# Sharing the last column adds of each part between VectorE and GpSimd, with moved parts and earlier first loads, in a normalised graph layer on eight cores

## The chip, the cores and the metric

The program runs on the 8 cores of one Trainium2 chip. Each core has five engines with instruction queues of their own: TensorE (PE; its weight loads are listed as PEld), VectorE (DVE), ScalarE (ACT), GpSimd (POOL) and SyncE (SP). An engine takes its queue strictly in order, and an instruction that waits holds up all behind it. In this program the odd cores (1, 3, 5, 7) are the workers. The even cores run a small filler program: one fill of a buffer, then 20 passes of ScalarE over it.

The metric is the device time of the slowest core in microseconds, given as the median of several runs.

## The reference, cut to what matters

```python
def _layernorm(x, axis=-1, eps=1e-05):
    ...
def _L0_gnn_ref(x, adj, W, b):
    deg = adj.sum(axis=1)
    dis = (deg + 1e-08) ** (-0.5)
    a_norm = dis[:, None] * adj * dis[None, :]
    h = a_norm @ x
    return h @ W.T + b
h = jnp.maximum(_layernorm(x, axis=-1), 0.0)
x = x + _L0_gnn_ref(h, adj, L0_gnn_W, L0_gnn_b)
```

`x` is 8192 x 256 and `adj` 8192 x 8192, all float32; `W` is 256 x 256. The degree of every node (a row sum of `adj`) is needed before that node's row of `h` can be scaled by `dis` and multiplied.

## The kernel before

Each worker computes 2048 rows of the result, its own rows: 16 tiles of 128 rows, in four quarters of four tiles. It needs the degrees of all 64 tiles.

**The 48 tiles of others.** Their rows of `adj` are streamed whole (4.2 MB a tile). A tile comes in three row loads (`row_sb<-rows`, 1.4 MB each; R16.1 below is the second load of tile 16) into three slots of `row_sb`. Of each load ACT sums one half (L557) and DVE the other (L619). SP issues the next load into a slot only when both halves have been summed (`load_rows`). DVE adds the pieces (`degree`, L624), POOL takes the power (`power`, L754), ACT scales the normalised rows of `x` (L563), and only then PE can multiply the tile (L482).

**The chunks.** PE multiplies the transposed columns of `adj` that belong to the own rows. They come in 128 chunks of 512 KB (`at<-turned`): 2 tiles x 4 own tiles (512 columns each) or 4 tiles x 2 own tiles (256 columns each). They are held in 36 slots of `at` until PE has used them and they have been added up.

**The own degrees.** The degree of an own tile is a column sum over all chunks, so POOL adds each chunk to `at_sum` tile by tile (`add_chunk`, L744), each add waiting for the one before. This is done in six parts of own tiles, `PARTS = ((0, 4), (4, 4), (8, 2), (10, 2), (12, 2), (14, 2))`. When the last chunk of part e is added, DVE turns it (`own_degrees(e)`): a transpose (L675), a reduce (L679), 16 small copies (L685), a reduce (L691). Then POOL takes the power (L771), ACT scales the own rows (L587), and PE may multiply the own tiles of the part.

**The order.** All queues are sorted by hand-set steps. Step n is the time at which tile n of the others streams; row load n.0 stands at n + 0.17, n.1 at n + 0.5, n.2 at n + 0.83, and the sum on DVE of its half at n + 0.33, n + 0.67 and n + 1. `PART_BEGINS` and `PART_ENDS` spread the chunks of a part that are not loaded beside their own rows over a stretch of steps. `own_degrees(e)` stands `TURN_LAG` behind the last chunk of the part. After step 39 only rows of tiles 39 to 47 are streamed.

**The end.** Tiles 44 to 47 are handled late: their `hW` (rows of `h` times `W`) is made at the start, and their products (`late_products`, L525) come last, after the products of all other tiles, the evictions (`evict`) and the product with `W` (`times_w`, L512). Then DVE adds the `x` rows (L732), loaded into `x_back` and given the bias on POOL (L750), and SP stores them.

## Time and profile before

| what | value |
|---|---|
| median of 3 runs (lowest to highest) | 699.43 us (699.34 to 699.83) |
| the profiled execution's own time | 699.12 us |
| span of its slowest core (core 5) | 697.7 us |
| spans of the other workers | 696.5, 696.5, 696.8 us |
| spans of the filler cores | 666.4 to 666.6 us |
| busy share on core 5 | PE 75%, POOL 56%, DVE 52%, ACT 35% |
| bytes moved by core 5 | 282.10 MB, 404 GB/s over the span |

The time of an execution is 1.4 us above the span of its slowest core (699.12 against 697.7). All rows below are of core 5. An engine's idle time matters only where something on the way to the end waits for it.

### The profile page before, as it was taken

The numbers are of one execution on the slowest core, as the hardware profiler recorded it, in microseconds if no ns is written. First come the engines' busy times: TensorE is split into PE (matmuls) and PEld (weight loads), VectorE is DVE, ScalarE is ACT, GpSimd is POOL, SyncE is SP. The second block draws the span as 40 slices with busy tenths as digits, with TensorE's granted clock in tenths as the row PEclk, the third lists the DMA queues.
The fourth block names the chain that finished last, engine by engine and source line by source line (L and its number), as shares of the span: only waits on it lengthen the run. The fifth ranks groups of instructions, "written<-read, shape, count | busy, mean of one in ns | idle before, by whom it ended". The sixth has DMA issues, their size and how long they took to land.

```text
span 697.7 us, 6474 instructions; the slowest of 8 cores (666.4 to 697.7 us)
## 1 busy us (share of the span) xinstructions
PE 522.9 (75%) x1280; PEld 259.0 (37%) x1280; DVE 361.2 (52%) x548; ACT 241.8 (35%) x369; POOL 392.2 (56%) x386
## 2 busy tenths in 40 slices
PE   1849555455546967787477677899699999999997
PEld 0413222122212423232133232344244546666786
DVE  4546543345337555443444644755467565654653
ACT  2334331222133343332333323432234333444650
POOL 3643558899985424648576575458876664100005
PEclk9988886766768989789976799999899999999999
DMA  8999999999998999999999999999999999899994
GB/s 311 423 419 424 421 417 418 422 418 419 416 422 328 415 423 423 419 420 421 419 424 421 419 419 421 367 411 418 420 420 418 400 418 390 351 426 425 427 414 166
DMA packets 45687, 282.10 MB, mean 404 GB/s; under 512 B 5072, under 2 KB 5200, under 8 KB 27344
## 3 DMA queue, kind: packets, MB, share of 16 engines
q1 hardware_dynamic: 42768, 276.45, 96.0%
q10 hardware_dynamic: 2880, 5.24, 2.0%
q8 instruction: 11, 0.18, 0.1%
q14 instruction: 28, 0.23, 0.1%
HBM read 279.58 MB, written 2.10 MB: 404 GB/s over the span
## 4 chain that ended last, share of the span: by engine, by line
DMA 57%; POOL 15%; DVE 12%; PE 7%; issue 6%; SPq 1%; ACT 0%; POOLq 0%; DVEq 0%; ACTq 0%
DMA row_sb<-rows 45%; POOL at_sum L744 15%; DMA at<-turned 11%; DVE sums L619 8%; PE acc L525 3%; PE acc L512 2%; DVE parts L685 2%; PE acc L482 2%; DVE at L732 1%; DMA xs<-x_others 0%; POOL rstd L760 0%; PE acc L506 0%; DVE blocks L675 0%; DVE folded L679 0%; DVE xs L644 0%
## 5 line engine op out<-in xcount | busy, mean ns | idle before, releaser
L482 PE MATMUL acc<-at,xs 128*128 128x512 f32 (+1 forms) x752 | 357.9, 636 | 146.9 <-ACT xs L563 146.9
L744 POOL TENSOR_TENSOR at_sum<-at_sum,at 128x512 f32<-128x512 f32 (+1 forms) x282 | 324.8, 1152 | 100.4 <-DMA at<-turned 69.4
L619 DVE TENSOR_REDUCE sums<-row_sb 128x1 f32<-128x1368 f32 x143 | 224.7, 1574 | 288.0 <-DMA row_sb<-rows 288.0
L482 PEld LDWEIGHTS acc<-at,xs 128*128 128x128 f32 x752 | 158.0, 214 | 342.9 <-issue 340.3
L557 ACT ACTIVATE row_sb<-row_sb 128x1368 f32<-128x1368 f32 x143 | 191.6, 1340 | 265.0 <-DMA row_sb<-rows 264.6
L482 PE MATMUL acc<-at,hd_own 128*128 128x512 f32 (+1 forms) x280 | 107.9, 538 | 9.3 <-ACT hd_own L587 9.3
L754 POOL TENSOR_TENSOR dis<-dis,mhalf 128x1 f32<-128x1 f32 x48 | 26.5, 553 | 111.0 <-DVE dis L624 111.0
L482 PEld LDWEIGHTS acc<-at,hd_own 128*128 128x128 f32 x280 | 53.5, 192 | 62.6 <-issue 60.7
L563 ACT ACTIVATE xs<-xs,dis 128x256 f32<-128x256 f32 x44 | 22.4, 510 | 128.0 <-POOL dis L754 128.0
L760 POOL TENSOR_TENSOR rstd<-vare,mhalf 128x2 f32<-128x2 f32 x24 | 17.0, 708 | 56.5 <-DVE vare L639 56.5
L644 DVE TENSOR_SCALAR xs<-xs,mv,rstd 128x256 f32<-128x256 f32 x48 | 45.1, 972 | 2.9 <-POOL rstd L760 2.9
L525 PE MATMUL acc<-hW,at 128*128 128x256 f32 x128 | 27.8, 379 | 0.0
L557 ACT ACTIVATION_READ_ACCUMULATOR row_sb<-row_sb 128x1 f32 x143 | 26.7, 187 | 0.0
L525 PEld LDWEIGHTS acc<-hW,at 128*128 128x128 f32 x128 | 24.3, 190 | 3.3
L685 DVE COPY parts<-folded 32x2 f32<-32x2 f32 (+1 forms) x96 | 21.7, 226 | 3.4
L632 DVE BATCH_NORM_STATS2 stats<-xs 128x6 f32<-128x256 f32 x48 | 17.8, 414 | 5.4 <-DMA xs<-x_others 5.4
L587 ACT ACTIVATE hd_own<-hd_own,dis_own 128x256 f32<-128x256 f32 x16 | 7.1, 499 | 27.8 <-POOL dis_own L771 27.8
L771 POOL TENSOR_TENSOR dis_own<-dege_own,mhalf 128x2 f32<-128x2 f32 (+1 forms) x6 | 5.0, 836 | 19.5 <-DVE dege_own L691 19.5
L512 PE MATMUL acc<-blocks,at 128*128 128x256 f32 x48 | 13.2, 396 | 0.0
L663 DVE TENSOR_SCALAR hd_own<-hd_own,own_mv,own_rstd 128x256 f32<-128x256 f32 x16 | 11.0, 733 | 0.7 <-POOL own_rstd L764 0.7
L732 DVE SCALAR_TENSOR_TENSOR at<-acc,dis_own,at 128x256 f32<-128x256 f32 x16 | 6.9, 479 | 8.2 <-PE acc L525 8.2
L624 DVE TENSOR_REDUCE dis<-sums 128x1 f32<-128x11 f32 x48 | 7.9, 165 | 5.8 <-DVE sums L619 0.9
(44 smaller groups left out, 114.1 us busy)
## 6 DMA issues: line engine op xcount, KB each, us to landing
row_sb<-rows SPq DMA_DIRECT2D x96, 1368.0 KB, 11.3
at<-turned SPq DMA_DIRECT2D x126, 512.0 KB, 13.9
row_sb<-rows SPq DMA_DIRECT2D x47, 1360.0 KB, 12.0
xs<-x_others ACTq DMA_DIRECT2D x20, 256.0 KB, 7.9
hd_own<-x_own SPq DMA_DIRECT2D x4, 512.0 KB, 13.4
at<-x_own SPq DMA_DIRECT2D x4, 512.0 KB, 12.1
out<-at SPq DMA_DIRECT2D x8, 256.0 KB, 2.1
xs<-x_others SPq DMA_DIRECT2D x4, 256.0 KB, 3.5
```

The source lines that it names most:

```text
L482: last = pe.matmul(acc[h][a][:, at_column:at_column + T * CHUNKS[c][5]], scaled[:, h * T:(h + 1) * T], chunk_tile(c, j), start=(k == FIRST ...
L512: pe.matmul(acc[g][a][:, j * FD:(j + 1) * FD], agg(h, a)[:, m * T:(m + 1) * T], wT[:, h, :], start=False, stop=False)
L525: last = pe.matmul(acc[g][a][:, j * FD:(j + 1) * FD], chunk_tile(c, t - CHUNKS[c][2])[:, at_column:at_column + T], hW[:, i, :], start=Fals ...
L557: nc.scalar.activation(row_piece(q), row_piece(q), ACT.Copy, accum_out=row_sum(q)).then_inc(act_summed, 1)
L563: nc.scalar.activation(hd(n), hd(n), ACT.Relu, scale=dis[:, n:n + 1]).then_inc(hd_ready, 1)
L619: nc.vector.tensor_reduce(row_sum(q), row_piece(q), AX_X, ALU.add).then_inc(dve_summed, 1)
L632: nc.vector.bn_stats(stats[:, j, :], xs[:, g % GROUP_SLOTS, j, :]).then_inc(stats_done, 1)
L644: nc.vector.tensor_scalar(hd(n), hd(n), mv[:, i % 2, j, 0:1], rstd[:, i % 2, j:j + 1], ALU.subtract, ALU.mult).then_inc(x_normed, 1)
L685: nc.vector.tensor_copy(parts[to * QUADRANT:(to + 1) * QUADRANT, first:first + count, of], folded[of * QUADRANT:(of + 1) * QUADRANT, 0:QUA ...
L744: nc.gpsimd.tensor_tensor(columns, columns, chunk_tile(c, j), ALU.add).then_inc(chunk_added, 1)
L754: nc.gpsimd.tensor_tensor(dis[:, n:n + 1], dis[:, n:n + 1], mhalf[:, 0:1], ALU.pow).then_inc(dis_ready, 1)
L760: nc.gpsimd.tensor_tensor(rstd[:, g % 2, :], vare[:, :], mhalf[:, 0:GROUP], ALU.pow).then_inc(rstd_ready, 1)
```

## The change

1. Of the last 16 chunks of parts 0 and 1, and the last 8 of parts 2 to 5, those that are as wide as the part are "shared": POOL adds the first half of the chunk and DVE the second (512 columns), into the buffer `blocks`. That makes 16, 15, 5, 5, 4 and 3 shared chunks. The first shared chunk of a part is a copy, the others adds. DVE takes them at the chunk's step + 0.3.
2. Before the turn DVE adds `blocks` to `at_sum` ("joins": one instruction of 512 columns for parts 0 and 1, two of 256 columns for the others).
3. The parts begin and end elsewhere, and the turns have lags of their own. The last chunks of the six parts stand at steps 16.9, 28.9, 33.1, 34.3, 36.7 and 38.8 (before: 12.5, 28.9, 33.1, 34.8, 37.3, 39.0), the turns at 17.4, 29.3, 33.3, 34.6, 37.1 and 39.5 (before: 12.8, 29.2, 33.4, 35.1, 37.6, 39.3).
4. The first five loads of SP (four groups of `x`, and `wT`) are issued ahead of the branch on the core's number, by all cores; the filler cores wait for them.
5. Small moves: `x` groups 0.2 steps earlier, evictions 0.1 later in the queues, the `x_back` loads at step 46.5 instead of 48.5, that is ahead of the last row loads R46.1 to R47.4.

```diff
-PART_BEGINS = (7.0, 18.3, 31.3, 33.1, 34.5, 37.4)
-PART_ENDS = (12.5, 28.8, 32.9, 34.8, 36.9, 39.0)
+PART_BEGINS = (15.7, 20.2, 30.9, 32.6, 35.5, 36.7)
+PART_ENDS = (16.9, 28.8, 32.8, 34.3, 36.7, 38.8)
...
+SHARE = (16, 16, 8, 8, 8, 8)
+SHARE_LAG = 0.3
...
+    SHARED_OF.append([chunk for chunk in (_rest + _held)[max(0, len(_rest + _held) - SHARE[_e]):] if chunk[4] == _count])
...
-TURN_LAG, POWER_LAG, SCALE_LAG, PRODUCT_LAG = 0.3, 0.4, 0.5, 0.4
+TURN_LAG = (0.5, 0.4, 0.2, 0.3, 0.4, 0.7)
+POWER_LAG, SCALE_LAG, PRODUCT_LAG = 0.1, 0.2, 0.2
+TURN_STEP = [step + lag for step, lag in zip(PART_STEP, TURN_LAG)]
...
-X_AHEAD = 2.3
+X_AHEAD = 2.5
...
-EVICT_STEP = [44.7 + 0.1 * i for i in range(QUARTERS)]
-BACK_STEP = [48.5 + 0.1 * i for i in range(QUARTERS)]
+EVICT_STEP = [44.8 + 0.1 * i for i in range(QUARTERS)]
+BACK_STEP = [46.5 + 0.1 * i for i in range(QUARTERS)]
...
+    + [(min(max([CHUNKS[c][0] + SHARE_LAG] + [TURN_STEP[e - 1] + 0.01] * (e > 0)), TURN_STEP[e] - 0.01), 8, "add", k)
+       for k, (c, e) in enumerate(zip(SHARED, SHARED_PART))]
...
+        for i in range(GROUP_SLOTS):
+            nc.sync.dma_start(xs[:, i], x_others[i]).then_inc(x_loaded[i], 16)
+            if i == LATE_GROUPS - 1:
+                nc.sync.dma_start(wT, w_turned).then_inc(w_loaded, 16)
 
         number = nc.partition_id()
...
+            def add_half(k):
+                c, e = SHARED[k], SHARED_PART[k]
+                wait_for_chunk(dve, c)
+                half = slot(AT_SLOT[c])[:, BANK:2 * BANK]
+                if k == 0 or SHARED_PART[k - 1] != e:
+
+                    if e == 0:
+                        dve.wait_ge(late_done, LATE)
+                    else:
+                        dve.wait_ge(quadrants_folded, e)
+                    nc.vector.tensor_copy(blocks[:, :], half).then_inc(half_added, 1)
+                else:
+                    dve.wait_ge(half_added, k)
+                    nc.vector.tensor_tensor(blocks[:, :], blocks[:, :], half, ALU.add).then_inc(half_added, 1)
+
             def own_degrees(e):
 
 
                 first, count = PARTS[e]
                 dve.wait_ge(chunk_added, ADDED[PART_LAST[e] + 1])
...
+                if e in SHARED_PART:
+                    dve.wait_ge(half_added, max(k for k, of in enumerate(SHARED_PART) if of == e) + 1)
+                    columns = at_sum[:, T * first:T * (first + count)]
+                    for i in range(QUARTER_TILES // count):
+                        if i:
+                            dve.wait_ge(halves_joined, JOINS[e] + i)
+                        nc.vector.tensor_tensor(columns, columns, blocks[:, T * count * i:T * count * (i + 1)], ALU.add
+                                                ).then_inc(halves_joined, 1)
...
-                for j in range(tiles):
+                for j in range(tiles // 2 if c in SHARED else tiles):
                     pool.wait_ge(chunk_added, ADDED[c] + j)
                     nc.gpsimd.tensor_tensor(columns, columns, chunk_tile(c, j), ALU.add).then_inc(chunk_added, 1)
```

## Rows read from the trace of the kernel before

**Rows 1.** The page: span, and GB/s moved in 40 equal slices.
```profile
span 697.7 us, 6474 instructions; the slowest of 8 cores (666.4 to 697.7 us)
...
GB/s 311 423 419 424 421 417 418 422 418 419 416 422 328 415 423 423 419 420 421 419 424 421 419 419 421 367 411 418 420 420 418 400 418 390 351 426 425 427 414 166
```
**Rows 2.** Windows of 10 us; columns: busy of each engine, PEclk, DMA share, GB/s.
```profile
0.00:10.00 10.00, 1.09 (x4) 0.68 (x4) 3.01 (x12) 0.00 (x0) 3.74 (x14) 1.00 0.66 229
210.00:220.00 10.00, 3.89 (x8) 1.58 (x7) 9.04 (x24) 2.70 (x6) 6.00 (x7) 0.71 0.73 271
...
440.00:450.00 10.00, 10.00 (x21) 4.37 (x20) 9.46 (x21) 4.82 (x10) 4.22 (x4) 0.85 0.87 335
...
540.00:550.00 10.00, 10.00 (x32) 5.89 (x31) 7.09 (x10) 3.38 (x5) 6.82 (x8) 1.00 0.96 380
...
590.00:600.00 10.00, 10.00 (x32) 5.89 (x31) 7.29 (x19) 4.34 (x9) 1.25 (x2) 1.00 0.79 302
```
**Rows 3.** Waits of all engines: total us, times, longest.
```profile
DVE sums L619 <- DMA row_sb<-rows: 288.0, 121, 6.6
...
DVE blocks L675 <- POOL at_sum L744: 12.1, 6, 2.9
```
**Rows 4.** DVE in order of time around the turn of part 0.
```profile
204.26 1.58 DVE L619 TENSOR_REDUCE sums<-row_sb 128x1 f32<-128x1368 f32 x1 [4.23 <-DMA row_sb<-rows]
...
210.07 0.71 DVE L675 STREAM_TRANSPOSE blocks<-at_sum 128x512 f32<-128x512 f32 x1 [2.95 <-POOL at_sum L744]
...
215.97 1.57 DVE L619 TENSOR_REDUCE sums<-row_sb 128x1 f32<-128x1360 f32 x1
```
**Rows 5.** DVE around the turns of parts 1 and 5.
```profile
437.70 0.71 DVE L675 STREAM_TRANSPOSE blocks<-at_sum 128x512 f32<-128x512 f32 x1 [2.71 <-POOL at_sum L744]
...
583.11 1.57 DVE L619 TENSOR_REDUCE sums<-row_sb 128x1 f32<-128x1360 f32 x1 [0.67 <-DMA row_sb<-rows]
...
587.95 0.45 DVE L675 STREAM_TRANSPOSE blocks<-at_sum 128x256 f32<-128x256 f32 x1 [2.65 <-POOL at_sum L744]
...
592.39 1.58 DVE L619 TENSOR_REDUCE sums<-row_sb 128x1 f32<-128x1368 f32 x1
```
**Rows 6.** PE and ACT in order of time near the end.
```profile
641.33 3.89 PE L482 MATMUL acc<-at,xs 128*128 128x512 f32 x9 [0.59 <-ACT xs L563]
...
666.22 27.79 PE L525 MATMUL acc<-hW,at 128*128 128x256 f32 x128
...
680.72 0.51 ACT L567 ACTIVATE hW<-hW,dis 128x256 f32<-128x256 f32 x1 [1.17 <-POOL dis L754]
```
**Rows 7.** The chain and SP's queue at the start.
```profile
1.07 0.78 SPq L404
...
2.53 0.87 SPq L434 DMA_DIRECT2D xs<-x_others  x2
...
4.86 0.90 SPq L426 DMA_DIRECT2D row_sb<-rows  x2
```
**Rows 8.** Groups of POOL and DVE by shape: count, busy us, mean ns.
```profile
L744 POOL TENSOR_TENSOR at_sum<-at_sum,at 128x512 f32<-128x512 f32 x222 | 281.3, 1267 | 90.1 <-DMA at<-turned 66.6 <-POOL at_sum L744 1.1
L744 POOL TENSOR_TENSOR at_sum<-at_sum,at 128x256 f32<-128x256 f32 x60 | 43.6, 726 | 10.3 <-DMA at<-turned 2.7
...
L619 DVE TENSOR_REDUCE sums<-at 128x1 f32<-128x512 f32 x2 | 1.4, 682 | 0.4 <-DMA at<-rows 0.4
```
**Rows 9.** L644, a DVE operation between SBUF and SBUF: duration min/median/max.
```profile
L644 DVE TENSOR_SCALAR xs<-xs,mv,rstd x48: 401/1179/1496, 7.7 to 613.4; 128x256 f32<-128x256 f32 x48
```
**Rows 10.** POOL and DVE in order of time: adds without and beside L644.
```profile
204.40 5.50 POOL L744 TENSOR_TENSOR at_sum<-at_sum,at 128x512 f32<-128x512 f32 x4 [0.45 <-POOL at_sum L744]
...
218.46 5.51 POOL L744 TENSOR_TENSOR at_sum<-at_sum,at 128x512 f32<-128x512 f32 x4
...
219.31 1.99 DVE L644 TENSOR_SCALAR xs<-xs,mv,rstd 128x256 f32<-128x256 f32 x2
```
**Rows 11.** POOL in order of time up to the turn of part 1.
```profile
428.71 2.68 POOL L744 TENSOR_TENSOR at_sum<-at_sum,at 128x512 f32<-128x512 f32 x2 [4.72 <-DMA at<-turned]
```

More of the change, by code:

```diff
@@ L114 @@
     load_between(_begin, _end, _rest + _held)
+    SHARED_OF.append([chunk for chunk in (_rest + _held)[max(0, len(_rest + _held) - SHARE[_e]):] if chunk[4] == _count])
 CHUNKS.sort()
+SHARED, SHARED_PART = [], []
+for _e in range(len(PARTS)):
+    for _c, _chunk in enumerate(CHUNKS):
+        if _chunk[1:] in SHARED_OF[_e]:
+            SHARED.append(_c)
+            SHARED_PART.append(_e)
 ADDED = [0]
-for _chunk in CHUNKS:
-    ADDED.append(ADDED[-1] + _chunk[3])
+for _c, _chunk in enumerate(CHUNKS):
+    ADDED.append(ADDED[-1] + (_chunk[3] // 2 if _c in SHARED else _chunk[3]))
 def in_part(c, e):
@@ L127 @@
 PART_STEP = [CHUNKS[c][0] for c in PART_LAST]
-TURN_LAG, POWER_LAG, SCALE_LAG, PRODUCT_LAG = 0.3, 0.4, 0.5, 0.4
+TURN_LAG = (0.5, 0.4, 0.2, 0.3, 0.4, 0.7)
+POWER_LAG, SCALE_LAG, PRODUCT_LAG = 0.1, 0.2, 0.2
+TURN_STEP = [step + lag for step, lag in zip(PART_STEP, TURN_LAG)]
+JOINS = [sum(QUARTER_TILES // PARTS[b][1] for b in range(e) if b in SHARED_PART) for e in range(len(PARTS) + 1)]
 UNITS = []
@@ L139 @@
             continue
-        _known_at = _t + 1 if _kind == "other" else PART_STEP[part_of(_t)] + PRODUCT_LAG
+        _known_at = _t + 1 if _kind == "other" else TURN_STEP[part_of(_t)] + PRODUCT_LAG
         UNITS.append((max(_known_at, _step + 0.1), _c, _j))
@@ L190 @@
 _slots = in_slots([LAST_OF_CHUNK.get(c, NEVER) for c in range(len(CHUNKS))] + [NEVER] * (AGG_SLOTS + QUARTERS + len(END_WIDTHS)),
-                  sum(step < PART_STEP[HALF_PARTS - 1] + 0.6 for step, *_ in CHUNKS))
+                  sum(step < TURN_STEP[HALF_PARTS - 1] + 0.3 for step, *_ in CHUNKS))
 AT_SLOT = _slots[:len(CHUNKS)]
@@ L227 @@
     + [(0.6, 5, "late_hT", i) for i in range(LATE)] + [(0.9, 5, "late_hW", i) for i in range(LATE)]
-    + [(PART_STEP[e] + SCALE_LAG, 2, "scale_own", e) for e in range(len(PARTS))]
+    + [(TURN_STEP[e] + SCALE_LAG, 2, "scale_own", e) for e in range(len(PARTS))]
     + [(EVICT_STEP[i], 4, "evict", a) for i, a in enumerate(FINAL_QUARTERS)])
@@ L236 @@
     + [(OWN_NORM_STEP[m], 5, "own_norm", m) for m in range(OWN_TILES)]
-    + [(PART_STEP[e] + TURN_LAG, 6, "own_degrees", e) for e in range(len(PARTS))]
+    + [(TURN_STEP[e], 6, "own_degrees", e) for e in range(len(PARTS))]
+    + [(min(max([CHUNKS[c][0] + SHARE_LAG] + [TURN_STEP[e - 1] + 0.01] * (e > 0)), TURN_STEP[e] - 0.01), 8, "add", k)
+       for k, (c, e) in enumerate(zip(SHARED, SHARED_PART))]
     + [(EVICT_STEP[i], 7, "evict", a) for i, a in enumerate(FINAL_QUARTERS)])
@@ L243 @@
     + [(OWN_STATS_STEP[b], 3, "power_own_var", b) for b in range(QUARTERS)]
-    + [(PART_STEP[e] + POWER_LAG, 4, "power_own", e) for e in range(len(PARTS))]
+    + [(TURN_STEP[e] + POWER_LAG, 4, "power_own", e) for e in range(len(PARTS))]
     + [(ADD_STEP[i], 5, "bias", a) for i, a in enumerate(FINAL_QUARTERS)])
@@ L347, in build_program @@
         chunk_added = sem("chunk_added")
+        half_added = sem("half_added")
+        halves_joined = sem("halves_joined")
         blocks_turned = sem("blocks_turned")
@@ L382, in row_sum, with wait_for_chunk @@
             return sums[:, n % SUM_SLOTS, at_column:at_column + 1]
+        def wait_for_chunk(engine, c):
+            engine.wait_ge(chunk_loaded[AT_SLOT[c][0]], 16 * (AT_SLOT[c][1] + 1))
         def wait_for_slot(engine, at_slot):
@@ L389, in wait_for_slot @@
                 engine.wait_ge(chunk_added, ADDED[before + 1])
+                if before in SHARED:
+                    engine.wait_ge(half_added, SHARED.index(before) + 1)
             elif at_slot[0] == SUM_SLOT:
@@ L431, in load_chunk @@
                 sp.dma_start(slot(AT_SLOT[c]), turned[c]).then_inc(chunk_loaded[AT_SLOT[c][0]], 16)
-            for i in range(GROUP_SLOTS):
-                sp.dma_start(xs[:, i], x_others[i]).then_inc(x_loaded[i], 16)
-                if i == LATE_GROUPS - 1:
-                    sp.dma_start(wT, w_turned).then_inc(w_loaded, 16)
             for _, _, what, i in LOAD_ORDER:
@@ L670, in own_degrees @@
                 dve.wait_ge(chunk_added, ADDED[PART_LAST[e] + 1])
-                if e == 0:
-                    dve.wait_ge(late_done, LATE)
-                if e:
-                    dve.wait_ge(quadrants_folded, e)
+                if e in SHARED_PART:
[6 more added lines that the diff above has]
+                                                ).then_inc(halves_joined, 1)
+                    dve.wait_ge(halves_joined, JOINS[e + 1])
+                else:
+                    if e == 0:
+                        dve.wait_ge(late_done, LATE)
+                    if e:
+                        dve.wait_ge(quadrants_folded, e)
                 nc.vector.transpose(blocks[:, 0:T * count], at_sum[:, T * first:T * (first + count)]).then_inc(blocks_turned, 1)
@@ L721, in _ @@
                     own_degrees(i)
+                elif what == "add":
+                    add_half(i)
                 else:
@@ L805, in build_program, with _ @@
             everything = at[:, :, :].rearrange("p s c -> p (s c)")
+            @idle.sync
+            def _(sp):
+                for i in range(GROUP_SLOTS):
+                    sp.wait_ge(x_loaded[i], 16)
+                sp.wait_ge(w_loaded, 16)
             @idle.vector
```

1 line of the change is left out of this document (added).

## The prediction

> **What bounds the kernel now.** I began with the slices of the page. DMA moves 411 to 427 GB/s in all but seven of the forty [rows 1]. So the kernel is a stream of bytes, and a change that moves no fewer bytes can win only where the stream breaks. I take 421 GB/s as the full rate, the middle of the undisturbed slices. A 10 us window at rate r then loses 10 x (1 - r/421) us. The windows that stand out lose 4.6 us at the start, 3.6 at 210, 2.0 at 440, 1.0 at 540 and 2.8 at 590 [rows 2]. Smaller dips follow each, so the breaks past the start are worth some 12 us by the slices of [rows 1].
>
> Next come the waits, to see what breaks the stream. DVE waits 12.1 us in all for POOL's adds, once ahead of each of the six turns [rows 3]. While it waits, and while it turns, it sums no rows, SP gets no row slot back, and the DMA queue runs dry. At part 0 the last sum before the turn ends at 204.26 + 1.58 = 205.84 us and the next at 215.97 + 1.57 = 217.54 [rows 4]. That gap is 11.7 us, of which 2.95 are the wait for POOL. At part 5 it is 584.68 to 593.97, or 9.3 us with 2.65 of waiting [rows 5]. The breaks at 210 and 590 us lie directly behind these turns.
>
> Last I read PE's end. At 641.33 us PE has waited 0.59 us for tile 43's scaled rows, so it has just used up its backlog [rows 6]. From there the products, evictions and late products run through to 666.22 + 27.79 = 694.0 us. So the end is tied to the arrival of tile 43's rows (step 44) plus a fixed 53 us of PE work and 3.7 us of adding and storing. A microsecond of DMA that is saved ahead of step 44 is worth a microsecond at the end, as long as PE has no backlog of its own. What is saved behind it is worth nothing.
>
> **The first loads.** SP reads the core's number at 1.07 us and issues its first load at 2.53; rows follow from 4.86 [rows 7]. Behind the change the same instructions stand in another order. The `x` loads (1.3 MB, 3.1 us of DMA at full rate) start up to 2.53 - 1.07 = 1.46 us sooner, and the first row load goes out when it did. So the rows share the DMA with less of `x`. Gain 0 to 1.5 us; I take 1.2.
>
> **The adds that move.** In the saturated stretches POOL's 512-column adds follow each other every 1.41 us ([rows 10]: four in 5.50, so a duration of 1.27 and 0.14 between) and the 256-column ones take 0.73 + 0.14 [rows 8]. The change takes 31 adds of the first kind (16 + 15 shared chunks) and 34 of the second (17 chunks, two each) from POOL: 31 x 1.41 + 34 x 0.87 = 73 us. DVE gets 48 instructions of 512 columns and 10 joins. No row has a DVE add of two SBUF operands. The nearest is a 512-column reduce at 0.68 us [rows 8], the floor. Above it stands what L644 shows: 0.40 us at best but 1.18 as the median [rows 9], so a DVE operation may sit out most of a POOL add. Ceiling 0.68 + 1.27 = 1.95 us; I take 1.1, the floor plus a random share of POOL's 1.27. Some 58 x 1.1 = 64 us on DVE are covered by the 288 us in which DVE now waits for rows [rows 3]; without that cover they would delay sums directly. Uncovered is what falls into a gap: a join of about 1.1 us ahead of each turn.
>
> The open price is what a DVE add does to POOL's next add. Beside two L644 POOL's four adds took 5.51 us instead of 5.50 [rows 10], so a short DVE operation costs POOL nothing; one of 0.68 us may. I call this cost d and bound it by 0 and 0.55 us (0.68 less the 0.14 between adds), and take 0.05, near the row. The Trainium skill, page "SBUF — State Buffer", section "SBUF: two separate sides", states that a VectorE operation with two SBUF inputs and a GpSimd operation that reads SBUF exclude each other for a whole instruction. By that rule d would stand at its ceiling and the sum below would come out near the first rival. The median of L644 fits the rule for DVE's side; POOL's 5.51 us does not show it for POOL's.
>
> **Part 0, the largest.** Its held chunks now come in one burst: 15 pairs of others' tiles, 8 own pairs and tile 16's two, 25 chunks with four row loads between. Behind the first landing the DMA needs 24 x 0.524 + 4 x 1.401 = 18.2 MB, 43.2 us. Then a chunk and R17.0 (4.6 us) and its sum (1.6) bring DVE to the turn at 49.4 us. POOL needs 14 + 16 + 4 = 34 adds, 47.9 us, and two powers (1.3): 49.2 + 16 d. So DVE waits 16 d - 0.2 = 0.6 us. The gap becomes 0.6 + 1.1 (join) + 5.9 (turn, [rows 4]) + 1.6 = 9.2 instead of 11.7 us: 2.5 us saved. But fewer loads are queued behind: before the turn's gap was covered by three row loads and three chunks, now by three row loads and one chunk, 2.5 us less cover. Net 0; +0.6 at d = 0, -8.0 at d = 0.55.
>
> **Part 1.** The turn stands between the same sums. POOL had caught up with the DMA by 428.71 us [rows 11]. Of its last adds one of 1.41 us goes, but the last chunk lands after the row load ahead of it, so at most half of the 2.71 us wait [rows 5] goes: 0.7 us saved against a join of 1.1. I take -0.4, from -1.1 to +0.3.
>
> **Parts 2 to 4.** Their turns come one to two row sums sooner, POOL has 8.7, 8.7 and 7.0 us less to add, and each join costs about 1.1 us. The stream loses 1.0 us behind part 3 [rows 2], next to nothing behind part 2, and about 1 behind part 4 (the slice of 390 GB/s, [rows 1], loses 1.3). I take +0.5 for the three, from -5 (three joins and one last add of 1.1 us each, 4.4 us, and 0.6 of POOL) to +2.0.
>
> **Part 5.** Its turn moves behind R39.0's sum, 8 us after the last chunk has landed (two row loads of 3.3 us and a sum), so the wait of 2.65 us goes. The gap becomes 1.0 (two short joins, POOL idle) + 4.4 (turn, [rows 5]) + 1.6 + 0.4 (an L644) = 7.4 instead of 9.3 us, with one chunk (1.2 us) less behind it. I take +0.7, from 0 to +2.6.
>
> **The rest.** `x_back` now goes ahead of R46.1 and delays the last rows by 2.1 MB, 5 us. Before, the last quarter of the late products began at 694.0 - 27.8/4 = 687.1 us, and its scaled rows were ready at 681.2 [rows 6], 5.9 us ahead. So 0.9 us of cover is left and the cost is nothing; without it each microsecond counts.
>
> **The sum.** 1.2 + 0 - 0.4 + 0.5 + 0.7 = 2.0 us less. On the profiled execution (699.12 us, span 697.7) that gives 697.1; the median stands 0.3 above it, so 697.4 us. The ends of the terms add up to -14.1 and +7.0 us; not all will fall to one side. Likeliest case alone: 695 to 698.
>
> **Rivals.**
>
> *The adds hold each other up (slower).* Place: part 0's burst, where POOL has no slack. At d = 0.55 part 0 loses 8.0 us, part 1 1.1, parts 2 to 4 some 3; start and part 5 give back 1.9: about 10 us slower. At d = 0.35 (16 x 0.3 = 4.8 us more than taken, and 1.5 in the others) it is 4.3 us slower, 703.7 us, which I take for it. It decides from d = 0.18 on, where 16 x 0.13 uses up the 2.0 us. For it: L644's median, and the exact balance of 49.2 against 49.4. Against: POOL's undisturbed pitch. Chance 0.28.
>
> *No change shows.* The savings at the gaps are given back by joins and by the thinner queue behind each turn, or PE has a backlog at step 44 (it has 0.59 us to spare, [rows 6]). For it: every saved wait has a join beside it, 12.1 us against 6 x 1.1. Time 699.4. Chance 0.2.
>
> *All six waits go (much faster).* 12.1 - 6.6 + 1.2 = 6.7 us: 692.7 us, if POOL's relief also lets the powers of `dis` through sooner. Against: the thinner queue. Chance 0.16.
>
> The forecast has 0.36. Changes under 0.2% (1.4 us) can hardly be told from none here. Faster 0.52, within 0.2% 0.20, slower 0.28. The range reaches from beyond the fast rival to the slow one at d = 0.35: 691.5 to 703.7 us.
>
> **What would show it.** First `x` load near 1.1 us and rows near 4.9; POOL's 512-column adds still near 1.27 us in the burst (d), DVE adds near 1.1; waits of DVE ahead of the turn near 1 us at part 0, none at part 5, 2 at part 1; the window behind part 0's turn (now near step 17.4) still losing about 4 us, behind part 5 under 3; tile 43's rows on PE 2 us sooner, and PE without idle time behind them. It would be wrong if POOL's adds stretch in the burst, if DVE waits for chunks there and rows stall with it, or if PE still has work left when tile 43 comes.

## The result, and the profile after

The changed kernel takes 711.96 us in the median of 4 runs (710.96 to 713.14); the kernel before took 699.63 us in the runs beside it. The ratio is 1.0181, with a 95% interval from 1.0169 to 1.0194: 12.3 us slower, outside the predicted range. The profiled execution took 713.14 us, its span 711.7 us (core 3), 14.0 us more than before.

The page of the changed kernel: span, and GB/s in 40 slices, as [rows 1].

```profile
span 711.7 us, 6571 instructions; the slowest of 8 cores (669.3 to 711.7 us)
...
GB/s 258 415 421 427 420 423 420 426 421 421 424 417 414 414 422 248 412 420 420 420 419 420 418 422 420 302 419 418 418 376 381 424 393 411 373 411 417 410 414 127
```

It moves the same 282.10 MB at the same 420 GB/s between the breaks. The breaks are deeper: 248 behind part 0's turn (before 328), 302 behind part 1's (367), 376 and 381 behind those of parts 2 and 3 (before: no slice under 418 there but one of 400). Windows of the changed kernel, columns as in [rows 2]:

```profile
0.00:10.00 10.00, 1.09 (x4) 0.68 (x4) 3.02 (x12) 0.00 (x0) 3.77 (x14) 1.00 0.63 161
...
270.00:280.00 10.00, 9.57 (x16) 4.14 (x17) 9.13 (x21) 3.89 (x8) 5.94 (x5) 0.68 0.55 180
450.00:460.00 10.00, 7.88 (x19) 3.34 (x18) 7.17 (x18) 4.86 (x9) 1.70 (x3) 1.00 0.56 205
520.00:530.00 10.00, 7.87 (x15) 3.48 (x16) 9.52 (x13) 4.75 (x8) 5.23 (x6) 0.83 0.86 331
...
600.00:610.00 10.00, 10.00 (x38) 7.03 (x37) 8.52 (x26) 4.21 (x8) 0.70 (x1) 1.00 0.94 372
```

**Where the time went, by tile.** DVE adds up each tile's degree at one instruction (`degree`). How much later that starts than before gives a running account. It is 2.1 to 2.9 us late for the first tiles, 7.1 behind part 0 (tile 27, with equal bytes loaded), 9.4 at tile 30 behind part 1, 12.5 at tile 34 behind parts 2 and 3 (the kernel before turns part 3 only behind that tile), and 12.0 at tile 43, the one to which the prediction tied the end. From there to the end it takes 60.0 us in place of 58.0. So 12.0 + 2.0 = 14.0 us. This sets the slowest core of one execution (core 3) against that of another (core 5). Core for core, tile 43 is 10.3 to 13.4 us late on the four workers (11.2 in the median), and the tail is 1.1 to 1.9 us longer.

The waits of the changed kernel, as [rows 3]:

```profile
DVE sums L648 <- DMA row_sb<-rows: 256.3, 120, 9.1
...
DVE at_sum L721 <- POOL at_sum L800: 6.8, 3, 3.2
...
DVE at L788 <- POOL at L806: 4.5, 3, 3.2
```

DVE's waits for POOL ahead of the turns fell from 12.1 us to 6.8, as the change means them to, and the kernel is slower all the same. The reason stands beside the waits. DVE and POOL in order of time at part 0's turn (for DVE compare [rows 4]):

```profile
264.39 1.58 DVE L648 TENSOR_REDUCE sums<-row_sb 128x1 f32<-128x1368 f32 x1 [0.60 <-DMA row_sb<-rows]
...
269.30 0.69 DVE L721 TENSOR_TENSOR at_sum<-at_sum,blocks 128x512 f32<-128x512 f32 x1 [2.83 <-POOL at_sum L800]
...
271.70 5.82 DVE L739 COPY parts<-folded 32x4 f32<-32x4 f32 x16
...
277.72 3.06 DVE L648 TENSOR_REDUCE sums<-row_sb 128x1 f32<-128x1368 f32 x2
...
230.72 18.33 POOL L800 TENSOR_TENSOR at_sum<-at_sum,at 128x512 f32<-128x512 f32 x12
...
250.15 18.98 POOL L800 TENSOR_TENSOR at_sum<-at_sum,at 128x512 f32<-128x512 f32 x12
...
269.60 5.75 POOL L800 TENSOR_TENSOR at_sum<-at_sum,at 128x512 f32<-128x512 f32 x4
```

Two things are to be seen. In the burst POOL's adds follow each other every 1.53 to 1.58 us, not 1.41 [rows 10]. And while DVE turns, POOL runs four adds of the next part, three of them beside DVE's 16 copies, which take 5.82 us; before they took 4.08. From the end of the last sum ahead of the turn to the end of the first behind it, it is 13.3 us; the prediction said 9.2, and before it was 11.7. The six such gaps add up to 60.3 us before and 67.3 us after: 13.3, 13.0, 14.7, 10.2, 8.9 and 7.2 (before: 11.7, 10.6, 11.3, 8.5, 8.9 and 9.3).

Groups by shape, as [rows 8]:

```profile
L800 POOL TENSOR_TENSOR at_sum<-at_sum,at 128x512 f32<-128x512 f32 x187 | 244.8, 1309 | 92.9 <-DMA at<-turned 75.3
L708 DVE TENSOR_TENSOR blocks<-blocks,at 128x512 f32<-128x512 f32 x41 | 45.8, 1116 | 2.3 <-DMA at<-turned 1.0
```

The DVE adds take 1116 ns in the mean (1.1 us was predicted); the 15 in part 0's burst take 1.37 us, the others 0.97. POOL's mean of 1309 hides the burst, since most of its adds have no DVE add beside them. SP's queue at the start, as [rows 7], and POOL and DVE at the end:

```profile
1.08 0.86 SPq L433 DMA_DIRECT2D xs<-x_others  x2
...
7.71 0.80 SPq L459 DMA_DIRECT2D row_sb<-rows  x2
...
697.85 9.29 POOL L806 TENSOR_TENSOR at<-at,xs 128x1024 f32<-128x1024 f32 x4
...
707.31 1.66 DVE L788 SCALAR_TENSOR_TENSOR at<-acc,dis_own,at 128x256 f32<-128x256 f32 x4 [0.65 <-POOL at L806]
```

The `x` loads start 1.45 us sooner, but the rows 2.85 us later. At the end PE is done at 706.04 us, yet POOL still adds the bias until 707.14, and the last DVE operations wait for that.

### The profile page after: what moved, and what is told of

It reads as the page before. It is cut to its first block, busy times and chain, and to the rows that moved or that the text cites. A ratio compares the mean times of both kernels' runs of the same rounds, so it can differ in the third digit from the quotient of the medians.

```text
span 711.7 us, 6571 instructions; the slowest of 8 cores (669.3 to 711.7 us)
## 1 busy us (share of the span) xinstructions
PE 535.5 (75%) x1296; PEld 265.7 (37%) x1296; DVE 409.5 (58%) x606; ACT 241.8 (34%) x369; POOL 343.5 (48%) x325
## 2 busy tenths in 40 slices
DMA packets 45687, 282.10 MB, mean 396 GB/s; under 512 B 5072, under 2 KB 5200, under 8 KB 27344
## 4 chain that ended last, share of the span: by engine, by line
DMA 69%; DVE 15%; POOL 7%; issue 4%; SPq 2%; ACT 1%; POOLq 1%; DVEq 0%; ACTq 0%
DMA row_sb<-rows 60%; DVE sums L648 9%; DMA at<-turned 8%; POOL at_sum L800 6%; DVE parts L739 3%; DMA at<-rows 2%; DVE at_sum L721 1%; POOL at L806 1%; POOLq L857 1%; SPq L437 1%; ACT row_sb L586 1%; ACT hd_own L616 0%; DVE blocks L729 0%; DVE folded L733 0%; POOL dis_own L827 0%
## 5 line engine op out<-in xcount | busy, mean ns | idle before, releaser
L511 PE MATMUL acc<-at,xs 128*128 128x512 f32 (+1 forms) x768 | 371.2, 644 | 146.6 <-ACT xs L592 146.4
L800 POOL TENSOR_TENSOR at_sum<-at_sum,at 128x512 f32<-128x512 f32 (+1 forms) x223 | 273.1, 1225 | 106.3 <-DMA at<-turned 85.5
L511 PEld LDWEIGHTS acc<-at,xs 128*128 128x128 f32 x768 | 165.3, 219 | 349.7 <-issue 346.4
L810 POOL TENSOR_TENSOR dis<-dis,mhalf 128x1 f32<-128x1 f32 x48 | 28.9, 602 | 156.3 <-DVE dis L653 156.3
L708 DVE TENSOR_TENSOR blocks<-blocks,at 128x512 f32<-128x512 f32 x41 | 45.8, 1116 | 2.3 <-DMA at<-turned 1.0
L673 DVE TENSOR_SCALAR xs<-xs,mv,rstd 128x256 f32<-128x256 f32 x48 | 44.5, 932 | 2.9 <-POOL rstd L816 2.9
L541 PE MATMUL acc<-blocks,at 128*128 128x256 f32 x48 | 13.2, 396 | 0.0
L526 PE MATMUL acc<-blocks,hd_own 128*128 128x256 f32 x16 | 5.8, 541 | 7.2 <-ACT hd_own L625 7.2
## 6 DMA issues: line engine op xcount, KB each, us to landing
row_sb<-rows SPq DMA_DIRECT2D x96, 1368.0 KB, 11.3
at<-turned SPq DMA_DIRECT2D x126, 512.0 KB, 13.3
hd_own<-x_own SPq DMA_DIRECT2D x4, 512.0 KB, 10.2
```

The costliest lines, as they stand in the source:

```text
L511: last = pe.matmul(acc[h][a][:, at_column:at_column + T * CHUNKS[c][5]], scaled[:, h * T:(h + 1) * T], chunk_tile(c, j), start=(k == FIRST ...
L673: nc.vector.tensor_scalar(hd(n), hd(n), mv[:, i % 2, j, 0:1], rstd[:, i % 2, j:j + 1], ALU.subtract, ALU.mult).then_inc(x_normed, 1)
L708: nc.vector.tensor_tensor(blocks[:, :], blocks[:, :], half, ALU.add).then_inc(half_added, 1)
L800: nc.gpsimd.tensor_tensor(columns, columns, chunk_tile(c, j), ALU.add).then_inc(chunk_added, 1)
L810: nc.gpsimd.tensor_tensor(dis[:, n:n + 1], dis[:, n:n + 1], mhalf[:, 0:1], ALU.pow).then_inc(dis_ready, 1)
```

## The experiments

Times are medians; the ratio is to the kernel before on the same chip, with its 95% interval. "Late" is how much later a tile's degree starts than in the kernel before.

**e1, first loads behind the branch again (changed kernel).** The five loads of `nc.sync` go back into the workers' branch.

> The changed kernel with the first five loads back behind the branch on the core's number; all else as changed. Theory A (reading the core's number waits behind the loads that SP issued ahead of it, so the first row load left 2.85 us later, and this shift stays to the end): first row load near 4.9 us again, 2.5 us less than the changed kernel, ratio to the kernel before about 1.0145. Rival (the late start is made up within the stream, which has slack elsewhere): ratio stays at 1.018.

Measured: 711.46 us, 1.0168 [1.0151, 1.0185]. The first tiles are 0.5 to 1.8 us late in place of 2.1 to 2.9. By the ratios 0.9 us come back, though the two intervals overlap. Theory A's 2.5 us falls; the rival's 1.018 is not told apart from this.

**e2, first loads ahead alone (kernel before).**

```diff
+        for i in range(GROUP_SLOTS):
+            nc.sync.dma_start(xs[:, i], x_others[i]).then_inc(x_loaded[i], 16)
+            ...
         number = nc.partition_id()
```

> The kernel before with only the first five loads ahead of the branch. Theory A (number read behind the loads): first row load near 7.7 us, tile 43's degree and the end 2.5 us later, about 702.1 us. Rival (what I forecast: earlier x loads, rows unchanged): 1.2 us faster, 698.4 us.

Measured: 700.59 us, 1.0018 [1.0008, 1.0028]: a loss of 1.3 us where the prediction had a gain of 1.2, and half of what theory A had. Rows are first issued at 6.41 us.

**e6, the number read ahead of the loads (changed kernel).** `nc.partition_id()` moves above the loads, all else stays.

> The changed kernel with the core's number read ahead of the first loads, which still stand ahead of the branch and are issued by all eight cores. Theory (the register loads of the number wait behind the loads just issued): the number takes 1.2 us again in place of 4.06, the first x load goes out near 2.3 us, the first row load near 5 us in place of 7.71, and the lag of the first tiles falls from 2.5 to under 1.2 us; 710 to 711 us. Rival (the loads of the four filler cores take the bandwidth, or the loss at the start is something else): first tiles 2 to 3 us late still, 711.5 to 712.5 us.

Measured: 713.46 us, 1.0203 [1.0188, 1.0218]. SP's queue, and the stretch from 5 to 10 us on core 6 (filler) and core 7 (worker), last column GB/s:

```profile
4.87 0.80 SPq L459 DMA_DIRECT2D row_sb<-rows  x2
```
```profile
5.00:10.00 5.00, 0.00 (x0) 0.00 (x0) 0.00 (x0) 1.00 0.98 221
...
5.00:10.00 5.00, 1.09 (x4) 0.68 (x4) 3.02 (x12) 0.00 (x0) 1.30 (x4) 1.00 1.02 196
```

The row load goes out as early as before (4.87 against 4.86), and the first tiles are still 1.7 to 2.6 us late. The theory falls. The rival holds for the tiles; the time lies above its 712.5. The filler core loads its `x` at 221 GB/s in just these microseconds, and the worker gets 196, together 417. In the kernel before core 7 had 342 GB/s there and core 6 had 10. On all four pairs the workers get 196 to 304 GB/s where they had 342 to 385, and a pair moves 417 to 487. No run lets the workers alone load ahead of the branch, so the fillers' part is read from these rates. In this profile core 6 loads 1.36 MB in the first 10 us that nobody uses.

**e3, `x_back` late again (changed kernel).** `BACK_STEP = [48.5 ...` in place of 46.5.

> The changed kernel with the x_back loads at step 48.5 again, behind the last rows. Theory A (x_back ahead of the last rows delays tile 47's power by 5 us, POOL's four bias adds of 2.3 us stand behind it and now end last): bias adds end before PE's last late product, 2.0 us less than the changed kernel, ratio about 1.015. Rival (the last rows were hidden behind PE, so the place of x_back makes no difference): ratio 1.018.

Measured: 711.88 us, 1.0173 [1.0156, 1.0190]. From tile 43's degree to the end the profile has 58.0 us in place of 60.0, and DVE no longer waits for the bias; but tile 43 was 13.2 us late in that execution. The tail is repaired; the time alone doesn't resolve it (0.6 us by the ratios).

**e4, the moved parts without sharing (changed kernel).** `SHARE = (0, 0, 0, 0, 0, 0)`.

> The changed kernel with nothing shared: POOL makes all adds again and there are no joins, but the parts stand where the change put them and the first loads stay ahead of the branch. Theory (the moved part 0 costs, and sharing is what keeps that cost small): in part 0's burst POOL has 50 adds of 1.41 us and 1.3 us of powers, 71.8 us, against 49.4 us until DVE could turn, so DVE waits 15 to 22 us ahead of part 0's turn and the kernel ends 8 to 20 us behind the changed one, 720 to 732 us. Rival (the joins and what DVE's adds do to POOL are the cost, wherever the parts stand): without them six joins of 0.7 to 1.0 us and 6.8 us of waits go, and the time falls below 708 us.

Measured: 734.03 us, 1.0497 [1.0479, 1.0515]. DVE at part 0's turn:

```profile
288.11 0.71 DVE L729 STREAM_TRANSPOSE blocks<-at_sum 128x512 f32<-128x512 f32 x1 [21.07 <-POOL at_sum L800]
```

A wait of 21 us, as worked out (15 to 22); the time is 2 us above the theory's 732. Where the parts now stand, sharing is worth 22 us; it pays for a burst that need not be there.

**e5, sharing alone (kernel before).** The shared adds and joins, with parts, turns, first loads and `x_back` at their old places.

> The kernel before with the sharing alone: parts, lags, first loads, x and x_back stand as before; the last chunks of each part are shared as in the change. Theory A (in the changed kernel the new part positions and their denser queue cost, while a DVE add costs POOL only 0.23 us): POOL's wait at the turn goes in parts 0, 4 and 5 (2.95, 1.43, 2.65 us), joins and one add take 1 to 2 us back in each, net 1 to 2 us faster, about 698 us. Rival (the adds themselves are the cost, through 64 us more DVE work and the shared port): 3 us or more slower, above 702.5 us.

Measured: 703.27 us, 1.0052 [1.0035, 1.0069]. From tile 1 to tile 27 none is more than 0.7 us late, so part 0's sharing costs nothing that shows at its old place. Behind part 1 tiles are 3.4 us late, behind part 4 up to 4.7. The forecast's side falls; the rival's "slower by 3 us or more" holds, but not only by its mechanism, as e16 shows.

**e7, one operand in place of two (changed kernel).**

```diff
-nc.vector.tensor_tensor(blocks[:, :], blocks[:, :], half, ALU.add)
+nc.vector.tensor_reduce(folded[:, 0:1], half, AX_X, ALU.add)
```

> The changed kernel, but DVE only reduces each shared half chunk to one column of a scratch buffer in place of adding it to blocks; it leaves out the second halves' part of the own degrees (all but the first shared chunk of each part). Waits, chunks, order and joins are the same. Theory (POOL's adds are drawn out by DVE operations with two SBUF operands): POOL's adds in the burst of part 0 go back from 18.3 to 19.0 us for 12 to 16.8 to 17.0, DVE's reduces take 0.68 us where its adds took 1.12, the wait of 2.83 us ahead of part 0's turn shrinks to under 0.8, the one of 3.23 ahead of part 2's under 2.5, and the kernel takes 708 to 710 us. Rival (any work of DVE draws out POOL's adds, or the waits come from the DMA that the chunks ride on): the adds stay above 18 us for 12, the wait at part 0 above 2.3 us, and the time within 711 to 713.

Measured: 708.19 us, 1.0118 [1.0102, 1.0133]. POOL in the burst, and DVE's group by shape:

```profile
231.62 16.74 POOL L800 TENSOR_TENSOR at_sum<-at_sum,at 128x512 f32<-128x512 f32 x12
...
249.01 16.71 POOL L800 TENSOR_TENSOR at_sum<-at_sum,at 128x512 f32<-128x512 f32 x12
```
```profile
L708 DVE TENSOR_REDUCE folded<-at 128x1 f32<-128x512 f32 x41 | 27.9, 681 | 2.4 <-DMA at<-turned 1.1
```

In the same stretch stand the same number of DVE operations on the same halves (1 copy and 15 others). With two operands from SBUF POOL's 24 adds take 18.33 + 18.98 us, with one 16.74 + 16.71. So d, the cost of a DVE add to POOL, is 3.86 / 15 = 0.26 us, and on DVE's side the operation falls from 1.12 to 0.68 us. The wait at part 0 went from 2.83 us to none; the one at part 2 stayed (3.22), where the theory had it under 2.5. Otherwise the theory holds: 4.4 us of the loss, by the ratios, hang on the second operand, through POOL's adds and DVE's together. The Trainium skill, page "SBUF — State Buffer", section "SBUF: two separate sides", says that a VectorE operation with two SBUF inputs and a GpSimd operation that reads SBUF exclude each other; these traces agree in kind, and the size, 0.26 us, lies below the ceiling of 0.55.

**e9, sharing in parts 0, 2 and 5 alone (kernel before), part 5's turn behind R39.0.** `SHARE = (16, 0, 8, 0, 0, 8)`.

> The kernel before, with sharing only in parts 0, 2 and 5, every part and load where it was before, and part 5's turn put behind the sum of R39.0, as the change has it. Theory (a gap at a turn that is shorter is worth its length): with the gaps that the runs showed, 10.3 us at part 0 in place of 11.7, 9.4 at part 2 in place of 11.2 and 7.2 at part 5 in place of 9.3, it saves 3 to 5.3 us, 694 to 696.5 us. Rival (the gaps are only half of it: adds on DVE in the stretches between, and slots that come free later, give it back): 698.5 to 701 us, with shorter gaps and no tile early at tile 43.

Measured: 701.39 us, 1.0025 [1.0014, 1.0035]: worse than either theory. The gaps did shrink (10.4, 10.4 and 7.6 us at parts 0, 2 and 5), and no tile came sooner (core 5 in both). At part 0 the sum ahead of the turn ended later, so the gap was shorter at its beginning, not at its end: a gap is no loss in itself. And part 1, which this kernel leaves alone, grew from 10.6 to 12.6 us behind the same wait for POOL. First the kernel before, then e9, DVE's copies and POOL beside them:

```profile
439.38 4.06 DVE L685 COPY parts<-folded 32x4 f32<-32x4 f32 x16
...
438.00 2.68 POOL L744 TENSOR_TENSOR at_sum<-at_sum,at 128x512 f32<-128x512 f32 x2
```
```profile
440.07 6.09 DVE L738 COPY parts<-folded 32x4 f32<-32x4 f32 x16
...
438.70 5.49 POOL L799 TENSOR_TENSOR at_sum<-at_sum,at 128x512 f32<-128x512 f32 x4
```

Of the two POOL adds in the kernel before, the first ends at 439.27, ahead of the copies, so one add runs beside them; in e9 three of the four do. The copies take 4.06 and 6.09 us. One by one, one copy of the 16 takes 1.14 us before, and three take 1.14 to 1.19 us in e9; all others take 0.16 to 0.17. So each add holds up one copy for about 1 us. This was a new theory, tested next.

**e11, POOL held at the turns (kernel before).** POOL's power for the own rows stands right behind the part's last add, so POOL waits while DVE turns.

```diff
+POWER_LAGS = (0.25, 0.15, 0.1, 0.25, 0.4, 0.4)
-    + [(PART_STEP[e] + POWER_LAG, 4, "power_own", e) for e in range(len(PARTS))]
+    + [(PART_STEP[e] + POWER_LAGS[e], 4, "power_own", e) for e in range(len(PARTS))]
```

> The kernel before with one edit: POOL's power for the own rows of parts 0 to 3 stands right behind the part's last add, ahead of the one or two chunks of the next part that it adds during the turn in the kernel before. So POOL waits while DVE turns. Theory (POOL's adds beside the turn draw out its 16 copies, and a shorter turn is worth its length): copies of 3.0 to 3.2 us at every turn in place of 4.08, 5.2, 5.97 and 4.36, 5 to 7 us less in the gaps of parts 0 to 3, and 693 to 696 us. Rival (copies are drawn out by something else, such as the four partitions groups they cross, or the queue behind a gap covers it): copies as before, or shorter with 698.5 to 700 us.

Measured: 699.53 us, 1.0001 [0.9992, 1.0009]. DVE at part 1's turn, and POOL:

```profile
439.14 0.71 DVE L676 STREAM_TRANSPOSE blocks<-at_sum 128x512 f32<-128x512 f32 x1 [2.71 <-POOL at_sum L745]
...
440.82 3.07 DVE L686 COPY parts<-folded 32x4 f32<-32x4 f32 x16
...
444.31 1.01 POOL L772 TENSOR_TENSOR dis_own<-dege_own,mhalf 128x4 f32<-128x4 f32 x1 [4.83 <-DVE dege_own L692]
```

The copies take 3.03 to 3.08 us at every turn, and the gaps of parts 0 to 3 shrink by 1.0, 1.0, 3.0 and 0.0 us. The time doesn't move. So the first half of the theory holds (POOL's adds draw out the copies) and the second falls (a shorter turn is not worth its length). The profiled core 3 has tile 43 1.8 us sooner than core 5 before, but core for core it is 0.1, 0.4, 1.9 and 0.5 us. The stream shows why so little arrives. Its rates around the turns of parts 0 and 2, first before, then e11:

```profile
200.00:240.00 40.00, 31.77 (x64) 13.60 (x64) 22.23 (x43) 15.78 (x26) 23.16 (x23) 0.82 0.93 377
500.00:530.00 30.00, 25.55 (x59) 12.05 (x60) 18.19 (x34) 10.21 (x16) 22.93 (x30) 0.89 1.02 420
```
```profile
200.00:240.00 40.00, 31.81 (x64) 13.69 (x64) 20.21 (x42) 15.81 (x25) 22.12 (x21) 0.85 0.95 379
500.00:530.00 30.00, 26.28 (x61) 12.61 (x62) 15.27 (x34) 10.31 (x16) 22.38 (x29) 0.89 1.02 420
```

At part 2, where the gap shrinks by 3.0 us, the stream never broke: 420 GB/s both times. At part 0 it loses as much as before (377 and 379). Only at part 1 does about 1 us arrive (tile 30), and half of it is left at tile 43. That fits the rival's second branch, that the loads queued behind a gap cover it. The Trainium skill, page "SBUF — State Buffer", section "SBUF: two separate sides", states that an fp32 copy from SBUF to SBUF on VectorE takes the port pair that it shares with GpSimd, and that the engine which starts first keeps the other out. The traces agree: a copy that meets an add takes 1.14 to 1.19 us in place of 0.16.

**e14, the same in the changed kernel.** `POWER_LAGS = (0.15, 0.15, 0.1, 0.4, 0.5, 0.8)`.

> The changed kernel with POOL's power for the own rows of parts 0 to 2 right behind the part's last add (and behind the powers of the tile that streams), so that POOL adds nothing beside these turns. Theory (copies drawn out by POOL are a term of the loss): copies of 3.0 to 3.2 us in place of 5.82, 5.75 and 5.16, 7 us less in these three gaps, 704 to 707 us. Rival (the loss is the waits and joins ahead of the turns and the stream takes up the rest): 709.5 to 712.5 us.

Measured: 706.58 us, 1.0096 [1.0080, 1.0112]. The copies of parts 0 to 2 take 3.03 to 3.08 us, the three gaps are 7.8 us shorter, and 5.9 us come back by the ratios. The theory holds: here the repair is worth most of its length, where the same repair of the kernel before (e11) was worth nothing. The 5.9 us are not what the change added, as the copies were drawn out before too. At parts 0 to 3 they took 4.1, 4.1, 6.0 and 4.4 us before and 5.8, 5.8, 5.2 and 3.0 after, 1.3 us more in all. What differs is the stream: behind parts 0 and 1 it falls to 180 and 205 GB/s in a window of 10 us, where it fell to 271 and 335 before ([rows 2]). There the shorter gaps do arrive: against the changed kernel tile 27 comes 1.8 us sooner and tile 30 5.1, core for core in the median.

**e10, part 0 at its old steps (changed kernel).** `PART_BEGINS[0]`, `PART_ENDS[0]` and its lag back to 7.0, 12.5 and 0.3.

> The changed kernel with part 0 alone back at its old steps (chunks from 7.0 to 12.5, turn 0.3 behind the last). Theory (the burst of part 0 at steps 15.7 to 16.9 is a step of its own in the loss): POOL no longer works at its limit ahead of the turn, no wait there, gap 10.3 us as in the run with sharing alone in place of 13.3, and the lag that tile 27 showed (7.1 us) falls to 2.5 to 3.5; 707 to 709 us. Rival (the stream's loss at part 0 is made up later by slots and by PE's backlog, so where part 0 stands doesn't matter): within 1 us of the changed kernel, 711 to 713 us.

Measured: 708.74 us, 1.0145 [1.0125, 1.0165]. Tile 27 is 1.7 us late in place of 7.1, part 0's gap is 9.9 us without a wait, and 2.5 us come back by the ratios. The theory holds.

**e15, three parts of the change undone and POOL held, at once.** Loads behind the branch, part 0 back, `x_back` late, and POOL held: e1, e10, e3 and e14 together.

> The changed kernel with four of its parts undone at once: first loads behind the branch, part 0 at its old steps, POOL held at the turns of parts 0 to 2, x_back at step 48.5. What stays is the sharing and the places of parts 1 to 5. Theory (the terms add up: 0.5 for the loads, 3.2 for part 0, 5.4 for the held adds, 0.8 for x_back): 9 to 10 us less than the changed kernel, 701.5 to 703.5 us. Rival (they overlap, as each lets the stream catch up on what another lost): 704 to 708 us.

Measured: 702.38 us, 1.0036 [1.0022, 1.0050]. The four took off 0.0013 + 0.0036 + 0.0085 + 0.0008 = 0.0142 of the ratio one by one, together 0.0145. The theory holds: they add up, as far as intervals of some 0.0015 to either side show it. What stays, 0.36% or 2.5 us, belongs to the sharing and the places of parts 1 to 5; part 2 still waits 3.23 us.

**e16, sharing alone with POOL held.** e5 with the edit of e11.

> Sharing alone (parts, turns and loads where the kernel before has them) with POOL held at the turns of parts 0 to 3. Theory (sharing alone lost its 3.6 us where POOL's adds, no longer waiting for DVE's half, ran beside the turns, so the hold gives it back, and PE is the bound from there): 699 to 700.5 us, no gain over the kernel before, with tile 43 level or sooner. Rival (the joins and the adds on DVE cost by themselves): 701.5 to 703.5 us.

Measured: 700.62 us, 1.0013 [1.0001, 1.0025], 0.1 us above the theory's range; tile 43 is still 1.7 us late in the median of the workers, where the theory had it level. Three quarters of sharing's 0.52% come back when POOL is held beside the turns: against e5 the copies are 3.7 us shorter in all, and two joins of 1.30 us, at parts 2 and 3, take 0.43. Sharing still gains nothing.

**e13, e11 with part 5's turn behind R39.0.**

> The edit of the run before this one, and part 5's turn behind the sum of R39.0, as in the changed kernel, with nothing shared. Theory: the wait of 2.65 us ahead of part 5's turn goes without a join to pay for, its gap falls from 9.29 us to 6.2 to 6.6, and that is worth 1.5 to 3 us more than the run before: 691 to 694 us. Rival (PE has a backlog there or the rows of tile 39 wait for slots anyway): within 0.7 us of the run before.

Measured: 699.70 us, 1.0003 [0.9994, 1.0011]. The gap is 6.5 us in place of 9.3, the time the same as e11's. The rival holds.

**e17 and e18, parts sooner (e11 with part 2, then parts 2 to 4, one step sooner).** These ask whether PE has become the bound in e11.

> The kernel before with POOL held at the turns, and part 2's chunks and turn one step sooner (30.3 to 31.9). Theory (PE is the bound: it waits 6.5 us near 503 us and 2.4 near 533 us in the run with POOL held, and its clock is lower behind each): own products of part 2 fill the first of these waits, and the time falls by 1 to 4 us, 695.5 to 698.5 us, with tile 43 no sooner than before. Rival (the stream of rows is the bound, and what PE does in between is covered): 699 to 701 us, the waits of PE only moved.

> The same with parts 3 and 4 moved too, each 0.8 to 1.2 steps sooner (32.1 to 33.8 and 33.7 to 36.1). Theory (PE is the bound): the wait near 533 us goes as well, 694.5 to 698 us. Rival (the stream is the bound): 699 to 701.5 us.

Measured: 706.76 us, 1.0103 [1.0081, 1.0125], and 707.67 us, 1.0107 [1.0083, 1.0131]. Both theories and both rivals miss: in e17 DVE waited 9.41 us for POOL ahead of the turn of part 2, whose adds had become a burst. The question stayed open.

**e19 and e20, less work for PE (e11 and the kernel before).**

```diff
-                for h in range(HALVES):
+                for h in range(1 if kind == "own" and t in (12, 13) else HALVES):
```

> The kernel before with POOL held at the turns, and 12 matmuls of PE left out: the products of own tiles 12 and 13 (part 4) with the second half of the 256 features, which so lacks their share. PE does this work behind part 4's turn, near 572 to 600 us, 3 to 5 us of it. Theory (with POOL held PE is the bound, with 1.8 us between tile 43's rows and the time at which PE takes them): the time falls by 1 to 2 us against the run with POOL held, 697.5 to 698.6 us, and PE waits for tile 43 again. Rival (stream and tail are the bound in both): 699.2 to 700 us, no difference between this run and its neighbour.

> The kernel before with the same 12 matmuls left out, and POOL not held. Theory (PE waits 0.59 us for tile 43 here already, so the arrival of these rows is the bound): within 0.6 us of the kernel before, 698.9 to 700.1 us, PE's wait for tile 43 longer by 3 to 5 us. Rival (PE's work is the bound in the kernel before too): 1.4 us or more faster, as the other run.

Both leave out the second half of the features for own tiles 12 and 13: 24 of 1280 matmuls by the page, some 6.9 us of PE. Measured: 699.26 us, 1.0004 [0.9992, 1.0015], and 699.57 us, 1.0004 [0.9993, 1.0014]. In e19 the rival holds, in e20 the theory, but for PE's wait for tile 43: it did not grow by 3 to 5 us (0.5 to 1.3 us on the four workers); one of 3.4 to 4.2 us stands near 589 us in its place. PE near tile 43 in e19, on the slowest core, and the window behind (PEclk is the third column from the right):

```profile
639.97 10.17 PE L483 MATMUL acc<-at,xs 128*128 128x512 f32 x24 [2.71 <-ACT xs L564]
```
```profile
640.00:645.00 5.00, 5.00 (x6) 0.50 1.00 423
```

With less work PE waits for tile 43 on all four workers (3.05, 1.20, 0.50 and 2.71 us). But tile 43's degree comes no sooner than in the kernel before: core for core 1.8 us later to 1.6 us sooner, 0.1 later in the median. So in e19 the stream sets when PE takes tile 43, and less work for PE gains nothing.

On two workers PE costs something besides. On this core the granted clock behind the wait is 0.50, the 1.2 GHz level, and the 24 matmuls take 10.17 us where 7.12 were enough before ([rows 6]). On core 3 of e11 a wait of 2.42 us at 533 is followed by a granted clock of 0.58 over 4 us, and PE then works without a wait to the end. It begins the late products 1.4 us later than that core did before, with tile 43 0.4 us sooner. Whether that is the whole reason in all executions isn't shown.

No kernel here is faster than the kernel before: e11 and e13 are level with it, and so are e19 and e20, which leave out products; the others are slower.

## Why the prediction was wrong, point by point

The steps that failed are the first loads, the price d, the turns' fixed length at parts 0 to 2, and the tail. Taken off one at a time, the pieces are worth 0.9 us (loads, e1), 2.5 (part 0's place, e10), 5.9 (POOL held, e14) and 0.6 (`x_back`, e3), and 2.5 us stay with the sharing and the other places (e15). Each is by ratios; the 0.9 and the 0.6 are not clear of noise. The 4.4 us of e7, which go with d, are no piece of this sum and may overlap with it.

**What bounds the kernel: right for losses, wrong for gains.** The 12.0 us by which tile 43 was late and 2.0 us of tail make up the span's 14.0. But the sum counts a microsecond less of gap as a microsecond of DMA, less the cover that it worked out. In e11 5 us less of gaps gave 0.5 us at tile 43 in the median and no time (interval -0.08% to +0.09%), as the stream does not break at part 2 and loses as much at part 0. The other condition, a backlog of PE, was written down and not put into the sum; it took what came sooner on core 3 of e11.

**The first loads: failed in sign.** The step said "the first row load goes out when it did", a gain of 1.2 us. It went out 2.85 us later: SP reads the core's number with two register loads, and behind the five issued loads these take 2.71 + 1.35 us, where they took 0.78 + 0.44 ahead of them. e2 measured a loss of 1.3. Even that wasn't the cause: with the row load back at 4.87 us (e6) the tiles were late all the same. The step left out that four filler cores now load 1.3 MB each in the same microseconds, though "by all cores" stood in the change.

**The adds that move: the DVE price was right in the mean (1.1 against 1.116 us) and low in the burst (1.37); d was wrong.** It was taken at 0.05 "near the row"; e7 gives 0.26. The row chosen had a DVE operation with one full operand from SBUF. Beside two of these POOL's adds kept their pace ([rows 10]), and so they did beside e7's reduces, which have one too. The rule that spoke against this stood in the text and was weighed against a row that could not test it.

**Part 0: "net 0" failed.** Its own formula, 16 d - 0.2, gives 4.0 us of wait at d = 0.26; measured 2.83. The turn itself was taken at 5.9 us from [rows 4], but POOL runs three adds beside the copies where about one ran before, and the copies take 1.74 us longer. So the gap came to 13.3 us in place of 9.2: 2.2 more of waiting, 1.7 of copies and 0.6 of a normalisation ahead of the wait, less 0.4 for a cheaper join. The gap is only 1.6 us longer than before, while tile 27 lost some 4.5 us against the first tiles. The rest is near the 2.5 us of thinner cover that the prediction had; that is an estimate, and no run shows it by itself. Put back (e10), part 0 returns 2.5 us.

**Part 1: "-0.4" was too small.** The wait of 2.71 us went, and the gap still grew from 10.6 to 13.0: a DVE add of 1.34 and a join of 0.69 ahead of the turn, a normalisation (L673) of 1.35 that now stands ahead of it, and copies of 5.75 in place of 4.06. Tile 30 is 3 us later relative to tile 28.

**Parts 2 to 4: "+0.5" failed** at part 2: its wait rose from 1.43 to 3.23 us at its new place (e15, without the other terms, keeps it), and its gap from 11.3 to 14.7. The joins were cheaper than taken (0.69 to 0.96 us, not 1.1).

**Part 5: the gap was right (7.2 against 7.4); its worth is not borne out.** e13 has a gap of 6.5 us there and gains nothing.

**The rest: "the cost is nothing" failed in the profile.** The cover was worked out for the late products alone. Behind the last power stand POOL's four additions of the bias (9.29 us), and DVE waited 4.5 us for them. The tail is 2.0 us longer; e3 repairs it in the profile, while its time is not told apart.

**The rivals.** The first rival's condition came true: d = 0.26 is past its 0.18. At that d its mechanism accounts for some 16 x 0.21 = 3.4 us against what was taken, about a quarter of the way from 697.4 to 711.96; e7 puts it at 4.4. What no rival had is the copies that POOL's adds draw out. Taking them away is worth 5.9 us in the changed kernel, the largest piece, though the copies are only 1.3 us longer in all than before.

## What to carry to other kernels

Before work is moved from GpSimd to VectorE, look for both engines in the same stretch of a trace with the operands that they will have: a row with one operand from SBUF does not price an operation with two, and small copies pay as well as large adds. An engine that is relieved does not stay idle: ask what it will run next to the stretch that you shorten. And before a shorter gap is counted as a gain, look whether the stream breaks behind it: the 3.0 us at part 2 were worth nothing where it ran on at 420 GB/s.
